# Sorting edges in five blocks of growing width, with the opening count on two engines

## The chip, the cores and the metric

The kernel runs on one core of a Trainium2 chip. The metric is the device time of one execution in microseconds. The kernel before takes 18257.27 us, the median of 3 runs (18254.73 to 18262.56). The core has five engines that matter here: PE (matrix products), DVE (vector work), ACT (scalar functions), POOL (GpSimd, which here issues indirect DMAs) and SP (which issues plain DMAs).

## The reference, cut to what matters

The graph has 12,500 nodes of 96 features and 212,500 edges (`src`, `dst`), the edges sorted by `dst`. Four graph blocks follow one another, each added to `x` behind a layer norm and a ReLU: three layers of graph attention, one layer of edge attention normalised over `src`, two layers of sums over `dst` with two matrix products each, and one mean over `dst`:

```python
h = jnp.maximum(_layernorm(x, axis=-1), 0.0)
x = x + _L0_gnn_ref(h, edge_index, ...)   # softmax over the edges of each dst, 3 layers
x = x + _L1_gnn_ref(h, ..., src, dst)     # softmax over the edges of each src (segment_sum by rows=src)
x = x + _L2_gnn_ref(h, ..., src, dst)     # segment_sum(h_nb[edge_src], edge_dst), twice
x = x + _L3_gnn_ref(h, edge_index, W, b)  # mean over dst
```

The second block sums over `src`, so the kernel first sorts the edges by source itself. Nothing in the reference fixes how; the change concerns this sort alone.

## The kernel before

The nodes lie in NT = 98 tiles of 128. `plan_edge_tiles` runs ahead of everything else. It calls, in order, `constants`, `lists_and_tails`, `load_ends`, `sort_by_source` and `lay_out`; each is one or more phases, and a phase ends in a barrier of all engines, so nothing of the next phase starts before the last engine is through.

The edges lie in SBUF as 128 rows of E_COLS = 1664 columns, edge r * 1664 + c in row r, column c. `b.own_i` holds each edge's source, `b.far_i` its destination.

**load_ends.** SP loads both lists. As soon as `own_i` is there, DVE runs `count_below` (L262): it shifts the source right by 7 bits (L264), casts it to bf16 as `own_tile` (L266), and then, for each j from 1 to 97, counts in each row how many of the 1664 edges have a tile below j (L270, one instruction of 1664 columns with an accumulated output, which the profile shows together with a short read of the accumulator). ACT does nothing in this phase. `Chain` makes DVE wait for each instruction before the next.

**sort_by_source.** A short phase turns the counts into `base`, the place of the first edge of every tile in every row, through two matrix products (L335, L337). The long phase then has three parts that run side by side.

DVE computes the place of every edge, in BLOCKS = 4 blocks of BLOCK_COLS = 416 columns (`sort_block`, L367). A block is a loop of 49 iterations over pairs of node tiles. For each of the two tiles it makes a mask of the edges in that tile (L373), a running sum over the columns that starts from `base` (L379, a scan that writes PSUM), carries the last value on into `base` (L387) and copies the running sum into `place` where the mask is set (L389). After a block it signals `blocks_sorted`. Behind the blocks DVE goes on with a second `count_below` for the destinations (L399), the matching of tiles for PE (L407) and the plan of runs (L420 to L536).

ACT copies, for every step of 26 columns (2 buffers r of 13), the places and the pairs (destination, source) into a small stage (L603, L604). It waits for the block that holds the step, and for the scatters that used the buffer one step earlier. There are SORT_STEPS = 64 steps, 16 to a block.

POOL issues, for each of the 1664 columns, one indirect DMA that scatters 128 pairs of 8 bytes into `edge_pairs` in DRAM (L633), 13 per stage. The phase ends when the last has landed, and the next phase reads `edge_pairs` back.

What follows the sort (layout, normalisation, the four graph blocks) is in phases of its own and is not touched by the change.

Of the kernel before, what the change touches and what calls it, by code (L numbers as in the profile page):

```python
# [24 lines left out]
P = 128  # L25
# [30 lines left out]
BLOCKS = 4  # L56
BLOCK_STEPS = SORT_STEPS // BLOCKS
BLOCK_COLS = E_COLS // BLOCKS
assert BLOCK_STEPS * BLOCKS == SORT_STEPS and BLOCK_COLS <= 512
# [114 lines left out]
def plan_edge_tiles(nc, g, src, dst):  # L174


    with ExitStack() as ctx:
        def sb(name, shape, dt=F32):
            return ctx.enter_context(nc.sbuf_tensor(name, shape, dt))

        def pb(name, shape):
            return ctx.enter_context(nc.psum_tensor(name, shape, F32))

        b = Buffers()
        b.tile_no = sb("tile_no", [P, TB])
# [5 lines left out]
        b.below = sb("below", [E_ROWS, E_COLS], BF16)  # L191

        b.source_count = sb("source_count", [E_ROWS, NT + 1])
# [12 lines left out]
        lay_out(nc, g, b, 1, b.destination_count)  # L206
# [32 lines left out]
def load_ends(nc, g, b, src, dst):  # L239

    with phase(nc, "tails_set", "own_loaded", "far_loaded", "count_steps") as (
            block, tails_set, own_loaded, far_loaded, count_steps):
# [13 lines left out]
        @block.vector  # L256
        def _(dve):
            dve.wait_ge(own_loaded, 32)
            count_below(nc, b, Chain(dve, count_steps), b.own_i, b.own_tile, b.source_count)


def count_below(nc, b, done, ends, node_tile, count):  # L262
# [38 lines left out]
def sort_by_source(nc, g, b):  # L301
# [5 lines left out]
    with ExitStack() as ctx:  # L307
        def sb(name, shape, dt=F32):
            return ctx.enter_context(nc.sbuf_tensor(name, shape, dt))
# [4 lines left out]
        mask = sb("mask", [E_ROWS, 2, BLOCK_COLS], BF16)  # L314
# [38 lines left out]
        running = b.ps_t[0:E_ROWS, :, 0:BLOCK_COLS]  # L353
        nothing = plan.ps_col[0:E_ROWS, 0:BLOCK_COLS]
        with phase(nc, "zero_steps", "masks_ready", "running_ready", "carried", "copy_begun", "placed", "blocks_sorted",
# [8 lines left out]
            def _(dve):  # L364
                Chain(dve, zero_steps)(nc.vector.memset(nothing, 0.0))

                def sort_block(n):  # L367

                    cols = slice(n * BLOCK_COLS, (n + 1) * BLOCK_COLS)
                    begun = n * NT  # L370
                    with dve.Fori(0, NT // 2) as i:
                        for r in range(2):
                            nc.vector.tensor_scalar(  # L373
                                out=mask[:, r, :], in0=b.own_tile[:, cols],
                                scalar1=g.iota[0:E_ROWS, bass.ds(i * 2 + r, 1)],
                                scalar2=None, op0=ALU.is_equal).then_inc(masks_ready, 1)
                        for r in range(2):
                            dve.wait_ge(masks_ready, i * 2 + (begun + r + 1))
                            nc.vector.tensor_tensor_scan(  # L379
                                out=running[:, r, :], data0=mask[:, r, :], data1=nothing,  # L380
                                initial=base[:, bass.ds(i * 2 + r, 1)], op0=ALU.add, op1=ALU.add)\
                                .then_inc(running_ready, 1)
                        for r in range(2):
# [4 lines left out]
                                                  running[:, r, BLOCK_COLS - 1:BLOCK_COLS]).then_inc(carried, 1)  # L388
                            nc.vector.copy_predicated(place[:, cols], mask[:, r, :].bitcast(U16), running[:, r, :])\  # L389
# [210 lines left out]
            def _(act):  # L600
# [5 lines left out]
                for n in range(BLOCKS):  # L606
# [4 lines left out]
                    with act.Fori(max(1, n * BLOCK_STEPS), (n + 1) * BLOCK_STEPS) as i:  # L611
# [1697 lines left out]
```

## Time and profile before

| | |
|---|---|
| median of the runs | 18257.27 us |
| the profiled execution's own time | 18277.13 us |
| its span (first to last instruction) | 18275.4 us |
| busy PE / DVE / ACT / POOL | 48% / 59% / 9% / 55% of the span |
| mean granted TensorE clock | 0.643 |

No engine is busy all the time: the kernel is a sequence of phases with different limits. So the shares over the whole span say little about a phase, and a change is read from the stretch of time in which it lies. Times in the rows are microseconds from the start of the span, unless they are marked as mean ns.

### The profile page before, as it was taken

What the parts mean: (1) busy time and instruction counts of PE and PEld (TensorE: products, weight loads), DVE (VectorE), ACT (ScalarE), POOL (GpSimd) and SP (SyncE); (2) the same over time, 40 slices, a digit from 0 to 9 for tenths busy, and PEclk for the clock granted to TensorE, in tenths of its full rate; (3) what the DMA queues carried; (4) which work ended last, traced back from release to release, by engine and by line L of the source; (5) the groups of instructions that cost most, each with busy time, mean ns of one, the idle gap of its engine ahead of it and who ended that gap; (6) DMA issues with size and microseconds to landing.
All of it is one profiled execution on the core that took longest, in us unless ns stands there. A gap on an engine that the chain in (4) does not pass through costs nothing. (4 is left out here: it accounts for less than half of the span.)

```text
span 18275.4 us, 254484 instructions
## 1 busy us (share of the span) xinstructions
PE 8835.1 (48%) x56921; PEld 6925.0 (38%) x56922; DVE 10749.0 (59%) x22252; ACT 1715.8 (9%) x4211; POOL 10107.0 (55%) x10273
## 2 busy tenths in 40 slices
PE   0005202445444444444454456556466656664666
PEld 0005202444443444434444445555323632461246
DVE  8897003555554555545555566666645764676467
ACT  0000000000000000000000011111132023103310
POOL 0777753777746777737777547777302710460055
PEclk9999995555555555555555566666555865685577
DMA  0000003444433434334433433333488749845984
GB/s 7 1 1 1 1 24 76 105 104 105 104 70 99 104 105 105 103 65 105 104 104 104 81 91 99 99 99 99 94 220 231 228 101 220 245 156 136 220 252 124
DMA packets 1622828, 2006.95 MB, mean 110 GB/s; under 512 B 424249, under 2 KB 1153267, under 8 KB 1622248
## 3 DMA queue, kind: packets, MB, share of 16 engines
q0 software_dynamic: 427520, 861.25, 19.9%
q1 hardware_dynamic: 970140, 732.93, 12.9%
q10 hardware_dynamic: 224784, 409.31, 9.5%
q14 instruction: 346, 2.83, 0.1%
q8 instruction: 38, 0.62, 0.0%
HBM read 1441.41 MB, written 443.43 MB: 103 GB/s over the span
## 5 line engine op out<-in xcount | busy, mean ns | idle before, releaser
L1429 POOL DMA_INDIRECT arena<-gat_table,idx_stage x5280 | 5200.4, 985 | 2380.8 <-issue 1647.2
L2132 POOL DMA_INDIRECT arena<-edge_rows,idx_stage x1488 | 1488.2, 1000 | 3635.7 <-ACT idx_stage L2120 3191.1
L1357 PE MATMUL ps_sum<-arena 128*128 128x100 f32 x14080 | 3066.5, 407 | 502.5 <-DVE arena L1737 414.3
L1357 PEld LDWEIGHTS ps_sum<-arena 128*128 128x128 f32 x14080 | 2904.1, 314 | 570.9 <-issue 570.9
L1352 DVE TENSOR_TENSOR acc<-acc,ps_sum 128x100 f32 x7040 | 1808.4, 257 | 1435.6 <-issue 465.8
L2050 PE MATMUL ps_rows<-arena 128*128 x5280 | 1750.2, 420 | 1195.6 <-issue 841.9
L1313 POOL DMA_INDIRECT arena<-kv_table,idx_stage x1760 | 1757.7, 999 | 763.7 <-issue 563.2
L1544 PE MATMUL ps_dst<-arena 128*128 x5280 | 758.0, 189 | 2621.0 <-DVE arena L1343 2405.4
L633 POOL DMA_INDIRECT edge_pairs<-pair_stage,place_stage x1664 | 1599.2, 961 | 719.3 <-issue 506.2
L2014 DVE CAST acc<-ps_rows 128x1152 bf16<-128x1152 f32 x660 | 896.1, 1358 | 1447.7 <-PE ps_rows L2050 1447.7
L1544 PEld LDWEIGHTS ps_dst<-arena 128*128 128x128 bf16 x5280 | 549.4, 104 | 2939.6 <-issue 2787.5
L2153 PE MATMUL ps_sum<-arena 128*128 128x96 bf16 (+1 forms) x22320 | 1287.3, 230 | 702.7 <-DVE acc L2186 638.8
L2153 PEld LDWEIGHTS ps_sum<-arena 128*128 128x128 bf16 x22320 | 1231.2, 113 | 759.3 <-DVE acc L2186 694.3
L2050 PEld LDWEIGHTS ps_rows<-arena 128*128 128x128 bf16 x5280 | 549.2, 104 | 2396.1 <-issue 2324.4
L1847 PE MATMUL ps_query<-arena 128*128 x3536 | 821.9, 427 | 989.9 <-DVE arena L1343 989.9
L1592 DVE TENSOR_TENSOR arena<-arena 128x32 f32<-128x32 f32 x660 | 131.3, 199 | 1798.7 <-DMA arena<-arena 1720.4
L1847 PEld LDWEIGHTS ps_query<-arena 128*128 128x128 f32 x3536 | 769.7, 330 | 1026.8 <-issue 1026.8
L2175 DVE TENSOR_TENSOR arena<-ps_iota,arena 128x2560 bf16<-128x2560 f32 x372 | 1050.6, 2824 | 12.7
L2019 ACT ACTIVATE acc<-ps_rows 128x1152 bf16<-128x1152 f32 x660 | 746.5, 1131 | 1786.0 <-PE ps_rows L2050 1786.0
L1329 DVE TENSOR_TENSOR arena<-ps_iota,dloc 128x1024 f32<-128x1024 f32 x660 | 801.2, 1214 | 1.0
L543 PE MATMUL run_ps_edges<-run_far_match,run_own_match 128*98 128x98 bf16 x1664 | 187.7, 288 | 1236.4 <-DVE run_far_match L407 1236.4
L1474 ACT ACTIVATE arena<-arena 128x32 f32<-128x32 f32 x660 | 150.2, 228 | 5377.4 <-DVE arena L1343 4479.6
(299 smaller groups left out, 9897.1 us busy)
## 6 DMA issues: line engine op xcount, KB each, us to landing
edge_rows<-acc SPq DMA_DIRECT2D x660, 592.0 KB, 5.4
arena<-arena SPq DMA_DIRECT2D x660, 400.0 KB
dloc_rows<-dloc_row_dram ACTq DMA_DIRECT2D x889, 256.0 KB
acc<-dloc_row_dram ACTq DMA_DIRECT2D x672, 256.0 KB
arena<-gat_table,idx_stage POOLq DMA_INDIRECT x5280
arena<-kv_table,idx_stage POOLq DMA_INDIRECT x1760
edge_pairs<-pair_stage,place_stage POOLq DMA_INDIRECT x1664, 2.1
arena<-edge_rows,idx_stage POOLq DMA_INDIRECT x1488
```

Source lines behind the costliest of these rows:

```text
L633: nc.gpsimd.indirect_dma_start(out=g.edge_pairs[:, :], out_offset=bass.IndirectOffsetOnAxis(ap=place_stage[:, r, k:k + 1], axis=0), in_=pa ...
L1313: nc.gpsimd.indirect_dma_start(out=ring[:, r, k, 0:width], out_offset=None, in_=table[:, :], in_offset=bass.IndirectOffsetOnAxis(ap=g.idx_ ...
L1352: done(nc.vector.tensor_tensor(sums, sums, part, ALU.add))
L1357: last = nc.tensor.matmul(ps_sum[:, k // 4, (k % 4) * P:(k % 4) * P + width], onehot[:, r, k, :], rows[:, r, k, 0:width], start=True, stop ...
L1429: nc.gpsimd.indirect_dma_start(out=g.gat_ring[:, r, k, :], out_offset=None, in_=g.gat_table[:, :], in_offset=bass.IndirectOffsetOnAxis(ap= ...
L1544: last = nc.tensor.matmul(ps_dst[:, k:k + 1], g.gat_onehot_t[:, r, k, :], g.alpha_parts[:, bass.ds(node_tiles[k], 1)], start=True, stop=True)
L1847: last = nc.tensor.matmul(ps_query[:, r, k // 4:k // 4 + 1, (k % 4) * D:(k % 4 + 1) * D], g.onehot_t[:, k, :], g.query[:, bass.ds(node_til ...
L2014: return engine_copy(rows[:, r, tiles, 0:DEG], ps_rows[:, tiles, 0:DEG])
L2050: last = nc.tensor.matmul(ps_rows[:, k:k + 1, 0:DEG], g.node_onehot_t[:, r % 2, k, :], g.parts[:, bass.ds(node_tiles[k], 1), :], start=Tru ...
L2132: nc.gpsimd.indirect_dma_start(out=bf16_ring[:, r, k].rearrange("p s w -> p (s w)"), out_offset=None, in_=g.edge_rows[:, :], in_offset=bas ...
L2153: last = nc.tensor.matmul(ps_sum[:, k, 0:end - first], g.run_onehot[:, r % 2, k * RUN + s, :], bf16_ring[:, r, k, s, first:end], start=s = ...
L2175: nc.vector.tensor_tensor(g.run_onehot[:, r % 2], ps_iota.unsqueeze(1).to_broadcast([P, SUPER * RUN, P]), g.run_local[:, r % 2].rearrange( ...
```

## The change

The block widths become a table of steps, (5, 10, 15, 17, 17) steps of 26 columns: 130, 260, 390, 442 and 442 columns. Every instruction of a block works on the block's own width; the buffers take the widest. The count in `load_ends` is split at tile 46. DVE counts tiles 1 to 45 as before. ACT waits until `own_tile` is there and takes tiles 46 to 97 with the Sign of (j - 0.5 - tile), whose sum over the row is (edges below) - (edges not below); DVE turns these 52 sums into counts with one instruction at the end. ACT waits for each of its own instructions before the next. The destination count keeps the old form, all on DVE.

```diff
-BLOCKS = 4
-BLOCK_STEPS = SORT_STEPS // BLOCKS
-BLOCK_COLS = E_COLS // BLOCKS
+ACT_FROM = 46
+BLOCK_STEPS = (5, 10, 15, 17, 17)
+BLOCKS = len(BLOCK_STEPS)
+BLOCK_ENDS = tuple(sum(BLOCK_STEPS[:n]) for n in range(BLOCKS + 1))
+BLOCK_MAX = max(BLOCK_STEPS) * 2 * SORT_COLS
...
+            done(nc.vector.tensor_scalar(out=b.halves[:], in0=g.iota[:], scalar1=-0.5, scalar2=None, op0=ALU.add))
+            count_below(nc, b, done, b.own_i, b.own_tile, b.source_count, ACT_FROM, tiles_ready)
+            dve.wait_ge(signs_summed, NT - ACT_FROM)
+            done(nc.vector.tensor_scalar(out=b.source_count[:, ACT_FROM:NT], in0=b.source_count[:, ACT_FROM:NT],
+                                         scalar1=0.5, scalar2=float(E_COLS // 2), op0=ALU.mult, op1=ALU.add))
+
+        @block.scalar
+        def _(act):
+            act.wait_ge(tiles_ready, 1)
+            for j in range(ACT_FROM, NT):
+                nc.scalar.activation(b.signs[:], b.own_tile[:], ACT.Sign, bias=b.halves[:, j:j + 1], scale=-1.0,
+                                     accum_out=b.source_count[:, j:j + 1]).then_inc(signs_summed, 1)
+                act.wait_ge(signs_summed, j - ACT_FROM + 1)
...
     done(nc.vector.tensor_copy(node_tile[:], b.node_tile_i[:]))
+    if tiles_ready is not None:
+        done.eng.sem_inc(tiles_ready, 1)
...
-    for j in range(1, NT):
+    for j in range(1, end):
...
-                    cols = slice(n * BLOCK_COLS, (n + 1) * BLOCK_COLS)
+                    wide = BLOCK_STEPS[n] * 2 * SORT_COLS
+                    at = BLOCK_ENDS[n] * 2 * SORT_COLS
+                    cols = slice(at, at + wide)
...
-                                out=mask[:, r, :], in0=b.own_tile[:, cols],
+                                out=mask[:, r, 0:wide], in0=b.own_tile[:, cols],
...
-                    with act.Fori(max(1, n * BLOCK_STEPS), (n + 1) * BLOCK_STEPS) as i:
+                    with act.Fori(max(1, BLOCK_ENDS[n]), BLOCK_ENDS[n + 1]) as i:
```

The scan, the carry and the masked copy are cut to `wide` in the same way.

## Rows read from the trace of the kernel before

**Rows 1.** By stretch: busy PE, PEld, DVE, ACT, POOL; then clock, DMA share, GB/s.

```profile
244.20:457.30 213.10, 0.00 (x0) 0.00 (x0) 185.86 (x392) 0.35 (x2) 1.41 (x3) 1.00 0.00 0
457.30:2564.00 2106.70, 413.51 (x2678) 373.29 (x2678) 1218.16 (x1957) 43.13 (x256) 1598.99 (x1664) 1.00 0.02 1
2564.00:18275.00 15711.00, 8420.46 (x54239) 6550.81 (x54239) 9155.79 (x19697) 1671.42 (x3954) 8499.99 (x8589) 0.58 0.49 127
```

**Rows 2.** POOL's waits before 2600 us: for whom, total us, times, longest.

```profile
POOL edge_pairs L633 <- ACT pair_stage L604: 213.1, 2, 212.8
```

**Rows 3.** One line's instructions, 457 to 1107 us, then 2000 to 2570 us (ns min/median/max).

```profile
L633 POOL DMA_INDIRECT edge_pairs<-pair_stage,place_stage x513: 955/962/1164, 458.5 to 1106.2; - x171
...
L633 POOL DMA_INDIRECT edge_pairs<-pair_stage,place_stage x447: 955/962/972, 1999.2 to 2563.2; - x149
```

**Rows 4.** Timeline of the opening count: start, us, engine, line, instruction.

```profile
49.33 1.03 DVE L266 CAST edge_own_tile<-edge_node_tile_i 128x1664 bf16<-128x1664 int32 x1
...
50.65 1.89 DVE L270 TENSOR_SCALAR_CACHE_REDUCE below<-edge_own_tile 128x1664 bf16<-128x1664 bf16 x1
...
52.58 1.89 DVE L270 TENSOR_SCALAR_CACHE_REDUCE below<-edge_own_tile 128x1664 bf16<-128x1664 bf16 x1
...
237.66 0.08 DVE L270 DVE_READ_ACCUMULATOR below<-edge_own_tile 128x1 f32 x1
```

**Rows 5.** Groups of ACT instructions by line and shape: busy us, mean ns.

```profile
L1978 ACT ACTIVATE arena<-acc 128x4704 bf16<-128x4704 f32 x12 | 49.5, 4123 | 10.9 <-DVE acc L1986 10.9
...
L1483 ACT ACTIVATE arena<-arena 4x1 f32<-4x1 f32 x66 | 13.4, 202 | 1318.5 <-DVE arena L1665 1318.5
...
L1123 ACT ACTIVATE spread<-spread,eps 128x98 f32<-128x98 f32 x4 | 1.5, 377 | 19.3 <-DVE spread L1107 19.3
...
L1158 ACT ACTIVATE spread<-spread 128x98 f32<-128x98 f32 x2 | 0.6, 285 | 86.9 <-DVE spread L1147 86.9
```

**Rows 6.** Timeline from the first block to the first scatter.

```profile
243.25 1.28 ACT L603 ACT_TABLE_LOAD   x1 [243.25 <-PEq L113]
...
249.06 0.56 DVE L373 TENSOR_SCALAR mask<-edge_own_tile,iota 128x416 bf16<-128x416 bf16 x2 [0.44 <-DVE place L389]
...
253.40 0.57 DVE L373 TENSOR_SCALAR mask<-edge_own_tile,iota 128x416 bf16<-128x416 bf16 x2 [0.43 <-DVE place L389]
...
457.29 0.21 ACT L603 ACTIVATE place_stage<-place 128x13 int32<-128x13 f32 x1 [212.75 <-DVEq L393]
457.41 0.21 ACT L604 ACTIVATE pair_stage<-pairs 128x26 int32<-128x26 int32 x1
...
458.53 1.16 POOL L633 DMA_INDIRECT edge_pairs<-pair_stage,place_stage  x1 [212.80 <-ACT pair_stage L604]
```

**Rows 7.** Groups of DVE instructions by line and shape: busy us, mean ns.

```profile
L379 DVE TENSOR_TENSOR_SCAN ps_t<-mask,base,run_ps_col 128x416 f32<-128x416 bf16 x392 | 401.7, 1069 | 0.0
...
L2064 DVE TENSOR_SCALAR arena<-acc,part_no 128x1024 bf16<-128x1024 bf16 x663 | 316.3, 477 | 9.9 <-DMA acc<-dloc_row_dram 9.8
...
L389 DVE COPY_PREDICATED place<-mask,ps_t 128x416 f32<-128x416 uint16 x392 | 237.5, 606 | 0.0
L1618 DVE TENSOR_TENSOR_SCAN arena<-arena 80x128 f32<-80x128 bf16 x528 | 218.1, 442 | 11.7
...
L373 DVE TENSOR_SCALAR mask<-edge_own_tile,iota 128x416 bf16<-128x416 bf16 x392 | 123.3, 355 | 83.7 <-DVE place L389 83.3 <-DVE run_ps_col L365 0.4
...
L778 DVE CAST dloc<-ps_t 128x128 bf16<-128x128 f32 x28 | 7.8, 280 | 0.0
```

**Rows 8.** Timeline where DVE's plan of runs ends.

```profile
1107.88 1.03 DVE L264 TENSOR_SCALAR edge_node_tile_i<-far_i 128x1664 int32<-128x1664 int32 x1 [0.30 <-DVE place L389]
...
1962.21 0.41 DVE L534 TENSOR_SCALAR run_run_row_i<-run_run_row 128x496 int32<-128x496 f32 x1
```

**Rows 9.** Busy time by stretch while the lists load, and behind the scatters.

```profile
80.00:100.00 20.00, 0.00 (x0) 0.00 (x0) 19.65 (x21) 0.00 (x0) 0.00 (x0) 1.00 0.00 0
...
2700.00:2800.00 100.00, 11.88 (x52) 7.42 (x52) 38.89 (x84) 0.00 (x0) 26.48 (x28) 0.61 0.29 76
```

More of the change, by code:

```diff
@@ L55 @@
 E_SLOTS = E_ROWS * E_COLS
-BLOCKS = 4
-BLOCK_STEPS = SORT_STEPS // BLOCKS
-BLOCK_COLS = E_COLS // BLOCKS
-assert BLOCK_STEPS * BLOCKS == SORT_STEPS and BLOCK_COLS <= 512
+ACT_FROM = 46
[3 more added lines that the diff above has]
+BLOCK_MAX = max(BLOCK_STEPS) * 2 * SORT_COLS
+assert BLOCK_ENDS[-1] == SORT_STEPS and BLOCK_MAX <= 512
 LAST_COLS = E - (E_ROWS - 1) * E_COLS
@@ L191, in plan_edge_tiles @@
         b.below = sb("below", [E_ROWS, E_COLS], BF16)
+        b.signs = sb("signs", [E_ROWS, E_COLS], BF16)
+        b.halves = sb("halves", [P, P])
         b.source_count = sb("source_count", [E_ROWS, NT + 1])
@@ L239, in load_ends @@
 def load_ends(nc, g, b, src, dst):
-    with phase(nc, "tails_set", "own_loaded", "far_loaded", "count_steps") as (
-            block, tails_set, own_loaded, far_loaded, count_steps):
+    with phase(nc, "tails_set", "own_loaded", "far_loaded", "count_steps", "tiles_ready",
+               "signs_summed") as (
+            block, tails_set, own_loaded, far_loaded, count_steps, tiles_ready, signs_summed):
         @block.gpsimd
@@ L258, in _, with count_below @@
             dve.wait_ge(own_loaded, 32)
-            count_below(nc, b, Chain(dve, count_steps), b.own_i, b.own_tile, b.source_count)
-def count_below(nc, b, done, ends, node_tile, count):
+            done = Chain(dve, count_steps)
+            done(nc.vector.tensor_scalar(out=b.halves[:], in0=g.iota[:], scalar1=-0.5, scalar2=None, op0=ALU.add))
[10 more added lines that the diff above has]
+                act.wait_ge(signs_summed, j - ACT_FROM + 1)
+def count_below(nc, b, done, ends, node_tile, count, end=NT, tiles_ready=None):
     done(nc.vector.tensor_scalar(out=b.node_tile_i[:], in0=ends[:], scalar1=P.bit_length() - 1,
@@ L313, in sort_by_source @@
         base = sb("base", [E_ROWS, NT])
-        mask = sb("mask", [E_ROWS, 2, BLOCK_COLS], BF16)
+        mask = sb("mask", [E_ROWS, 2, BLOCK_MAX], BF16)
         place = sb("place", [E_ROWS, E_COLS])
@@ L352, in sort_by_source @@
         plan = run_plan_buffers(nc, ctx)
-        running = b.ps_t[0:E_ROWS, :, 0:BLOCK_COLS]
-        nothing = plan.ps_col[0:E_ROWS, 0:BLOCK_COLS]
+        running = b.ps_t[0:E_ROWS, :, 0:BLOCK_MAX]
+        nothing = plan.ps_col[0:E_ROWS, 0:BLOCK_MAX]
         with phase(nc, "zero_steps", "masks_ready", "running_ready", "carried", "copy_begun", "placed", "blocks_sorted",
@@ L379, in sort_block @@
                             nc.vector.tensor_tensor_scan(
-                                out=running[:, r, :], data0=mask[:, r, :], data1=nothing,
+                                out=running[:, r, 0:wide], data0=mask[:, r, 0:wide], data1=nothing[:, 0:wide],
                                 initial=base[:, bass.ds(i * 2 + r, 1)], op0=ALU.add, op1=ALU.add)\
@@ L387, in sort_block @@
                             nc.vector.tensor_copy(base[:, bass.ds(i * 2 + r, 1)],
-                                                  running[:, r, BLOCK_COLS - 1:BLOCK_COLS]).then_inc(carried, 1)
-                            nc.vector.copy_predicated(place[:, cols], mask[:, r, :].bitcast(U16), running[:, r, :])\
+                                                  running[:, r, wide - 1:wide]).then_inc(carried, 1)
+                            nc.vector.copy_predicated(place[:, cols], mask[:, r, 0:wide].bitcast(U16), running[:, r, 0:wide])\
                                 .then_inc(placed, 1)
```

## The prediction

> **What bounds the kernel now.** I read the busy time by stretch first, then the waits of POOL, then the timeline at the two seams. The reader is to see this. From 457.3 to 2564 us POOL is busy 1599 of 2107 us while PE, DVE and ACT have idle time [rows 1]; its scatters come at (1106.2 - 458.5) / 512 = 1.265 us apiece at the start of this stretch and (2563.2 - 1999.2) / 446 = 1.2646 us at its end [rows 3], so the stretch is 1664 x 1.2656 = 2106 us of issue and nothing else. The only long wait of POOL in the sort is one of 212.8 us for the first stage of ACT [rows 2], and ACT waited as long for the first block of DVE [rows 6]. Ahead of the scatters there is thus a chain on DVE alone: the opening count, 50.65 to 237.74 us [rows 4], a short turn to `base`, then block 0, 244.2 to 457.3 us, in which POOL has next to nothing to do [rows 1]. The end of the sort is (first scatter) + 2106 us. Whatever brings the first scatter forward is gained in full if POOL never runs dry afterwards; whatever DVE does behind the first block is free, as its plan ends at 1962.6 us [rows 8], 600 us ahead of the last scatter.
>
> **The opening count.** Before, the count of one tile has a period of 52.58 - 50.65 = 1.93 us; 97 of them are 187.1 us, to 237.74 [rows 4]. After, DVE keeps 45: 86.8 us. In front comes one instruction of 128 x 128 (`halves`), which I price at 0.3 us by the 280 ns of the 128 x 128 cast [rows 7]; so `own_tile` is ready at 50.36 + 0.3 = 50.7 us, and DVE would be through at about 51.0 + 86.8 = 137.8.
>
> ACT takes 52 tiles from 50.75 us. ACT instructions of 98 and of 4704 elements take 285 and 4123 ns [rows 5], a slope of 3838 / 4606 = 0.833 ns; the form with a bias from memory takes 377 at 98, so 92 more [rows 5]. At 1664: 377 + 1566 x 0.833 = 1682 ns. What the trace does not show is ACT's accumulated output and its wait for its own instruction. Low end: DVE's period exceeds its main instruction by only 43 ns for both (1.929 - 1.886), giving 1.725 us a tile. High end: a whole smallest ACT instruction (202 ns, [rows 5]) plus 45, giving 1.93. Nearest is ACT's own small instruction, started 0.09 us before the last one ends as the 0.21 us ones at 457.29 and 457.41 do [rows 6]: 0.12 + 0.04 = 0.16, so 1.84 us. 52 x 1.84 = 95.7, to 146.5; with the correction on DVE (0.3) 146.8 us. ACT, not DVE, ends the count, by 9 us. **Saving 237.7 - 146.8 = 90.9 us**; 96.6 at the low price, 86 at the high one.
>
> What could cover or spoil this: the destination list still loads, but the DMA share is 0.00 from 80 us on [rows 9], so its wait does not end the phase. ACT is idle before 243 us, and a table load costs 1.28 us and ran ahead of ACT's wait (at 243.25, the stage at 457.29) [rows 6]; the one for Sign should run the same way, under the 50 us of loading, and costs 1.3 us if not. On ACT's queue nothing stands behind the new waits in this phase; DVE's final wait holds the barrier, which is the 9 us counted.
>
> Here the Trainium skill speaks against the edit. In this trace the count does 1664 columns in 1886 ns on DVE [rows 4], about one column per 1.04 ns behind a fixed part, and ACT by the rows above would do them in 1682. The Trainium skill, ScalarE: Activation LUTs, section "Rules for kernel authors", says that cheap functions belong on VectorE, up to about three times faster per element in bf16. By that rule ACT's 52 tiles would last longer than the whole count before; the mechanism is rival C.
>
> **Block 0.** Before, one pair of tiles takes 253.40 - 249.06 = 4.34 us [rows 6]; 213.1 / 49 = 4.35 [rows 1]. A pair issues two masks, two scans, two carries and two masked copies. From 416 columns to 130 only the part by column goes. The scan: 1069 ns at 416 and 442 at 128 columns with 80 rows in SBUF [rows 7] gives 2.18 ns; taking the same fixed 200 as for two cycles a column gives 2.08, which I use (it saves less). The masked copy: 606 ns; a fixed part like that of the cast (280 at 128 columns [rows 7], some 150 fixed) leaves 1.04 ns a column. The mask: 1024 columns take 477 ns in the same form, 416 take 355 or, in the undisturbed pairs (0.56 for two overlapped), about 320 [rows 6, 7]; slope 0.26. So a pair loses 2 x (2.08 + 1.04 + 0.26) = 6.76 ns for each column, 1.93 us for 286 columns, and takes 2.41 us. 49 x 2.41 = 118 us. **Saving 213 - 118 = 95 us.** With the scan's 2.18 it is 97.7. On the other side: masks that save nothing, or the sequencer holding short instructions back, which I bound at 0.2 us a pair, leave 85.
>
> **Does POOL run dry then?** Block 0 feeds 130 scatters: 130 x 1.2656 = 164.5 us. Block 1 (260 columns) takes 49 x (4.35 - 156 x 0.00676) = 161.5 us; but while POOL runs, DVE's pairs last (1107.58 - 457.5) / 147 = 4.42 instead of 4.35 [rows 6, 8], so 165 us. It is a tie: POOL may wait 0 to 2 us, 8 if the fixed part of a pair is larger than I think. I take 1. Then blocks 2 to 4: 49 x 4.24 = 208 us against 260 x 1.2656 = 329 us of scatters; 49 x 4.60 = 225 against 494; 225 against 559. No dry spell. All blocks together last 941 us instead of 863, five fixed parts instead of four; DVE begins 91 us earlier, so the destination count begins about 13 us earlier than at 1107.9, the plan ends near 1950, and the scatters end at 2564 - 185 = 2379: the added 78 us have 430 us of cover. The ACT stages are the same 128, the scatters the same 1664, in the same order.
>
> A second rule is worth weighing. POOL's period is 1.265 us both while DVE makes masks and long after [rows 3]. The Trainium skill, SBUF — State Buffer, section "SBUF: two separate sides", says that a VectorE instruction in a two-port mode locks GpSimd out while it writes descriptors. The change runs 392 masks beside the scatters where 294 ran; by that rule 98 x 0.33 = 32 us of the gain would go. By the row nothing does, and I count nothing.
>
> **Sum.** 90.9 + 95 - 1 = 185 us. The profiled execution would go from 18277.1 to 18092 us. It lies 19.9 us above the median of the runs, in the 15,711 us behind the sort as far as the trace can tell, since the sort is a count of equal periods; I subtract the same 185 from the median: 18257.3 - 185 = **18072 us**, 1.0% less.
>
> **The rivals.**
>
> *A. Only part arrives: ACT's count is dear or the narrow block keeps its cost.* For it: neither an accumulating ACT instruction nor a 130-column scan is in the trace. Against it: both slopes rest on two rows. If ACT needs 2.3 us a tile, the count ends at 50.75 + 120 = 171 and saves 67; if block 0 gains only 80, block 1 needs about 173 us against 164.5, another 8. 67 + 80 - 8 = 139 us: 18118 us.
>
> *B. The rest answers back.* The granted clock is 1.00 up to the scatters' end and 0.61 in 2700 to 2800 us, 0.58 in the mean afterwards [rows 1, 9]. PE now idles some 430 us ahead of the layout, not 600. If the clock were already down at its lower level there, PE's 12 us in that stretch [rows 9] would grow by less than 12 us; a small change of rhythm in the 15,711 us behind (0.1% of it is 16 us) may come on top, of either sign. 18072 + 25 = 18097 us, or 18050.
>
> *C. Slower.* ACT's sum of signs is the slow unit: with 95 from block 0 in hand, the kernel is slower once the count ends later than 237.7 + 94, that is from (331.7 - 51) / 52 = 5.4 us a tile. If summing made each column cost four of ACT's column times, a tile would take 4 x 0.833 x 1.664 + 0.3 = 5.85 us, the count would end at 50.75 + 304.2 + 0.3 = 355, 117.5 us late: 117.5 - 94 = 23 us slower, 18280 us. For it there is only that the accumulating form is unseen; against it are 4123 ns for 4704 elements, 0.88 ns each all in [rows 5]. The Trainium skill's rule above (ScalarE: Activation LUTs, "Rules for kernel authors") would give 3 x 1.886 = 5.66 us a tile and 18271 us; the row on ACT's own instructions disagrees.
>
> *D. The change does nothing.* If ACT started only behind DVE's share (the hand-over stands in DVE's queue before the counting, so I see no way) the count would last 87 + 96 = 183 us and save 5: 18158 us.
>
> **How the numbers follow.** The forecast with its own range, 18055 to 18090: 0.78. A: 0.10. B beyond that range: 0.07. C: 0.02. D: 0.02; something unseen, 0.01. For 8 in 10: the savings known from rows run from 86 + 85 - 8 = 163 to 97 + 98 = 195, that is 18062 to 18094; with B's rhythm on both ends, 18050 to 18100. A time within 0.2% (37 us) of before is about what a measurement cannot tell from no change. Faster than that: everything but C and the unseen, 0.96; within it: C at 23 us slower lies inside that bound, so 0.02; slower: 0.02, for C at over 6.2 us a tile and for a cost I have not named.
>
> **What would show it.** Count: ACT busy from 50.8 to about 146, a period of 1.84 us, DVE through near 138. Block 0: first mask near 153, pairs of 2.41 us, first scatter near 273 (458.5 - 186). One wait of POOL of some 1 us at its 131st scatter, none later; scatter period 1.265 still; last scatter near 2378. DVE's plan ending near 1950. Behind the sort, the stretch to the end stays 15,711 us within 20. Wrong would be: a first scatter later than 300 us, a wait of more than 10 us at the 131st, or a tail that moves by more than 25 us.

## The result and the profile after

The changed kernel takes 18110.89 us (median of 4 runs, 18106.67 to 18115.70) against 18256.00 us of the kernel before beside it (18253.07 to 18262.56): ratio 0.992 [0.9903, 0.9937], 145 us less. The forecast was 18072 with a range of 18050 to 18100: the change gains, but 39 us less than forecast, and the time lies outside the range. The profiled execution took 18115.7 us, its span is 18113.6.

**The opening count** in the changed kernel's timeline (start, us, engine, line, instruction); it answers to [rows 4]:

```profile
50.30 1.68 ACT L275 ACTIVATE signs<-edge_own_tile,halves 128x1664 bf16<-128x1664 bf16 x1 [36.66 <-DVEq L286]
...
50.61 1.89 DVE L290 TENSOR_SCALAR_CACHE_REDUCE below<-edge_own_tile 128x1664 bf16<-128x1664 bf16 x1
51.89 0.19 ACT L275 ACTIVATION_READ_ACCUMULATOR signs<-edge_own_tile,halves 128x1 f32 x1
52.11 1.68 ACT L275 ACTIVATE signs<-edge_own_tile,halves 128x1664 bf16<-128x1664 bf16 x1
...
137.30 0.08 DVE L290 DVE_READ_ACCUMULATOR below<-edge_own_tile 128x1 f32 x1
...
144.03 0.19 ACT L275 ACTIVATION_READ_ACCUMULATOR signs<-edge_own_tile,halves 128x1 f32 x1
144.33 0.19 DVE L268 TENSOR_SCALAR source_count<-source_count 128x52 f32<-128x52 f32 x1 [6.94 <-ACT signs L275]
```

One tile costs ACT 52.11 - 50.30 = 1.81 us: 1.68 for the sum of signs and 0.19 for a read of the accumulator, which overlap by 0.09. DVE is through at 137.4, ACT at 144.2; DVE then waits 6.94 us for ACT, as the idle time in the last row says.

**Block 0 and the seam to the scatters**, in the same timeline; it answers to [rows 6]:

```profile
153.60 0.42 DVE L395 TENSOR_SCALAR mask<-edge_own_tile,iota 128x130 bf16<-128x130 bf16 x2 [0.45 <-DVE place L411]
153.98 0.87 DVE L401 TENSOR_TENSOR_SCAN ps_t<-mask,base,run_ps_col 128x130 f32<-128x130 bf16 x2
...
155.31 0.29 DVE L411 COPY_PREDICATED place<-mask,ps_t 128x130 f32<-128x130 uint16 x1
156.03 0.42 DVE L395 TENSOR_SCALAR mask<-edge_own_tile,iota 128x130 bf16<-128x130 bf16 x2 [0.43 <-DVE place L411]
...
271.45 1.16 POOL L655 DMA_INDIRECT edge_pairs<-pair_stage,place_stage  x1 [118.93 <-ACT pair_stage L626]
```

A pair of tiles takes 156.03 - 153.60 = 2.43 us. Then come POOL's scatters of the whole sort (duration in ns min/median/max, first and last start; below it what POOL waited for: us, times), and, in a second view, POOL's waits before 2400 us (total us, times, longest); they answer to [rows 2, 3]:

```profile
L655 POOL DMA_INDIRECT edge_pairs<-pair_stage,place_stage x1664: 954/958/1704, 271.4 to 2374.7; - x185
```

```profile
POOL edge_pairs L655 <- issue: 506.7, 1662, 0.3
POOL edge_pairs L655 <- ACT pair_stage L626: 119.2, 2, 118.9
```

POOL waits for ACT twice, 118.9 us for block 0 and 0.3 us once more, at the 131st scatter. There is no dry spell. The last scatter starts at 2374.7 instead of 2563.2 us [rows 3]: the head of the kernel, up to the last scatter, gained **188.5 us**.

**Where 27 us of that went.** From the start of the last scatter to the end of the span it was 18275.4 - 2563.2 = 15712.2 us; it is 18113.6 - 2374.7 = 15738.9. Cutting both kernels by phase puts the loss into the three passes of `gat_edges` (the edges of the attention layers in the first graph block; a pass walks 22 chunks of 80 gathers) and hardly anywhere else: the pass over the second block's attention takes 2359 us before and 2362 after, and the stretch from the end of the third pass to the end of the span is 7784.4 and 7782.6. In these rows (stretch, its length, POOL's busy time in the gathers alone with their count, clock, DMA share, GB/s) the three passes of the kernel before, and then of the changed one:

```profile
3025.00:5431.00 2406.00, 1730.86 (x1760) 0.51 0.41 100
5552.00:7957.00 2405.00, 1731.66 (x1760) 0.51 0.41 100
8078.00:10491.00 2413.00, 1737.88 (x1760) 0.51 0.40 100
```

```profile
2839.00:5248.00 2409.00, 1736.87 (x1760) 0.51 0.40 100
5368.00:7791.00 2423.00, 1744.58 (x1760) 0.51 0.40 99
7912.00:10331.00 2419.00, 1744.13 (x1760) 0.51 0.40 99
```

The clock is 0.51 in all six, so it is not the clock. The passes last 27 us longer in sum, and POOL's gathers are busy 25 us longer. The page's groups (busy us, mean ns) say the same, and its third part (packets, MB) has one more line that moved. Of the kernel before and then of the changed one:

```profile
q14 instruction: 346, 2.83, 0.1%
...
L1429 POOL DMA_INDIRECT arena<-gat_table,idx_stage x5280 | 5200.4, 985 | 2380.8 <-issue 1647.2
```

```profile
q14 instruction: 403, 3.30, 0.1%
...
L1451 POOL DMA_INDIRECT arena<-gat_table,idx_stage x5280 | 5225.6, 990 | 2382.3 <-issue 1662.6
```

The same 5280 gathers, whose code the diff does not touch, cost 990 instead of 985 ns. The instruction queue fetched 57 packets more. A packet is 3.30 MB / 403 = 8.2 KB; counted by pass it is 105, 104, 104 packets before and 124, 123, 123 after.

### The profile page after: what moved, and what is told of

It reads as the page before. It is cut to its first block and busy times, and to the rows that moved or that the text cites. A ratio compares the mean times of both kernels' runs of the same rounds, so it can differ in the third digit from the quotient of the medians.

```text
span 18113.6 us, 255423 instructions
## 1 busy us (share of the span) xinstructions
PE 8858.6 (49%) x56921; PEld 6945.8 (38%) x56922; DVE 10699.5 (59%) x22542; ACT 1807.6 (10%) x4315; POOL 10127.3 (56%) x10273
## 5 line engine op out<-in xcount | busy, mean ns | idle before, releaser
L1335 POOL DMA_INDIRECT arena<-kv_table,idx_stage x1760 | 1759.2, 1000 | 766.2 <-issue 563.5
L1351 DVE TENSOR_TENSOR arena<-ps_iota,dloc 128x1024 f32<-128x1024 f32 x660 | 802.0, 1215 | 1.0
```

What stands on the lines that cost most here:

```text
L1335: nc.gpsimd.indirect_dma_start(out=ring[:, r, k, 0:width], out_offset=None, in_=table[:, :], in_offset=bass.IndirectOffsetOnAxis(ap=g.idx_ ...
```

## The experiments

The first theory came from the packets. The change shortens DVE's program ahead of the passes by 79 instructions (PE's, POOL's and SP's are as long as before, ACT's is 117 longer). In the compiled program an instruction takes 64 bytes, so a packet is as large as 128 of them, and DVE's loop of 463 instructions in the three passes now begins at 34, 22 and 10 within such a piece instead of 113, 101 and 89. (These lengths and places come from the compiled programs, not from a trace.) Each comparison below is against the kernel before on the same chip; the passes' lengths are in us.

**Restoring DVE's place.** 79 one-column memsets at the end of DVE's plan, 430 us ahead of the last scatter, where DVE has time:

```diff
                 dve.sem_inc(run_given, 1)
+                for k in range(79):
+                    nc.vector.memset(b.below[:, k:k + 1], 0.0)
```

> The changed kernel with 79 one-column memsets more at the end of DVE's plan of runs, where DVE has over 400 us to spare: they move DVE's later instructions in its program back to the place (in steps of 128 instructions of 64 bytes) that they have in the kernel before, and do nothing else. The first scatter should start near 271.4 us and the last near 2374.7 us as in the changed kernel, under every theory. Theory D (the loss behind the sort comes from where DVE's gat_edges loop of 463 instructions lies, seen as instruction fetches): the fetches go from 123-124 back to about 105 per gat_edges phase, the stretch behind the last scatter goes back to 15,712 us or less, and the time falls from 18111 to about 18070 us. Theory A (ACT's program is the one that lies badly) and theory S (the earlier start itself, or the clock, costs the tail): fetches and time stay, 18111 us.

Measured: 18087.85 against 18270.99 us, 0.9899 [0.9882, 0.9915], 183 us less. Passes 2403.9, 2406.6, 2406.2; 105, 104, 104 packets. Its page:

```profile
q14 instruction: 347, 2.84, 0.1%
...
L1453 POOL DMA_INDIRECT arena<-gat_table,idx_stage x5280 | 5194.4, 984 | 2382.4 <-issue 1655.3
```

79 instructions more, and the gain over the kernel before is 183 us instead of 145: the gathers are back at 984 ns. The intervals of the two ratios overlap, so the medians alone don't settle it; the three passes of the profiled executions, 34 us shorter in sum, point the same way, and so does the kernel before with 49 memsets, below.

**Restoring ACT's place instead**, by 11 small copies:

```diff
+                for k in range(11):
+                    nc.scalar.activation(b.signs[:, k:k + 1], b.own_tile[:, k:k + 1], ACT.Copy)
                 for n in range(BLOCKS):
                     act.wait_ge(blocks_sorted, n + 1)
```

> The changed kernel with 11 one-column copies more on ACT ahead of its wait for block 0, which lasts over 100 us: they move ACT's later instructions to the place modulo 128 that they have in the kernel before. Theory D: no effect, 18111 us, 123-124 instruction fetches per gat_edges phase. Theory A: 105 fetches per phase and about 18070 us. Theory S: 18111 us.

Measured: 18120.78 us, 0.9918 [0.9902, 0.9935]. Passes 2408.9, 2413.0, 2416.3; 124, 123, 123 packets. ACT's place is not it.

**The loss without the change.** 49 memsets at the same point of the kernel before, which put its loops at 34, 22, 10:

> The kernel before, with its four equal blocks and its whole count on DVE, and 49 one-column memsets more at the end of DVE's plan of runs, where DVE has 600 us to spare: they put DVE's gat_edges loops modulo 128 where the changed kernel has them. Theory D: 123-124 instruction fetches per gat_edges phase in place of 104-105, and 30 to 43 us slower than before, near 18292 us, with an unchanged sort (first scatter 458.5 us). Theories A and S: as before, 18256 us, 105 fetches.

Measured: 18306.02 against 18270.99 us, 1.0019 [1.001, 1.0029]: 35 us slower, with the sort as it was (first scatter 457.7, last 2561.1). Passes 2407.0, 2419.3, 2416.1. Its page:

```profile
q14 instruction: 403, 3.30, 0.1%
...
L1431 POOL DMA_INDIRECT arena<-gat_table,idx_stage x5280 | 5218.0, 988 | 2383.9 <-issue 1661.3
```

So the loss has nothing to do with the sort's work or its time. It comes with the length of DVE's program.

**Each half of the change alone**, DVE's place restored in both. The split count with four blocks of 416:

```diff
-BLOCK_STEPS = (5, 10, 15, 17, 17)
+BLOCK_STEPS = (16, 16, 16, 16)
```

> The split count alone, four blocks of 416 columns, with 100 one-column memsets at the end of DVE's plan of runs so that DVE's gat_edges loops lie as in the kernel before. The first scatter should come at 458.5 - 93 = 365 us. Theory D: the gain of the sort arrives whole, 18256 - 93 = 18163 us. Theories A and S: some of it is lost behind the sort, 18175 to 18205 us.

Measured: 18176.64 against 18270.99 us, 0.9946 [0.993, 0.9963], 94.4 less; last scatter 2469.5, 93.7 earlier.

The five blocks with the whole count on DVE:

```diff
-            count_below(nc, b, done, b.own_i, b.own_tile, b.source_count, ACT_FROM, tiles_ready)
...
+            count_below(nc, b, Chain(dve, count_steps), b.own_i, b.own_tile, b.source_count)
```

> The five growing blocks alone, the whole count on DVE as before, with 107 one-column memsets at the end of DVE's plan of runs so that DVE's gat_edges loops lie modulo 128 as in the kernel before. The first scatter should come at 458.5 - 94 = 364.5 us, with POOL's wait at its 131st scatter under 1 us. Theory D (only the place of DVE's gat_edges loops costs the tail): 104-105 instruction fetches per gat_edges phase, tail as before, 94 us faster than before: about 18177 us where before is 18271. Theory W (the wider blocks or the five loops cost something behind the sort, or on POOL): 18185 us or more.

Measured: 18172.0 against 18266.42 us, 0.9948 [0.9932, 0.9965], 94.4 less; last scatter 2469.4. The halves add up: 94.4 + 94.4 = 188.8, against 183.1 for both with DVE's place restored, and 188.5 in the head.

**Other places, to part place from packets.** 54 memsets in the changed kernel put the loops at 88, 76, 64:

> The changed kernel with 54 one-column memsets at the end of DVE's plan of runs: DVE's three gat_edges loops start at 88, 76 and 64 modulo 128. Good so far were 113, 101 and 89, bad 34, 22 and 10. Theory D with a threshold (a loop of 463 instructions stands in one more piece of 128 from some start on): the first phase has 105 fetches and 2404 us, the third 123 fetches and 2413 to 2418 us, the second either; 18095 us to 18115 us in all. Theory G (one good place for the whole program, whatever the loop): all three phases alike.

Measured: 18101.48 against 18266.42 us, 0.9909 [0.9892, 0.9925]. Passes 2401.2, 2410.6, 2419.4, with 105, 103 and 103 packets. 20 memsets put them at 54, 42, 30:

> The changed kernel with 20 one-column memsets at the end of DVE's plan of runs: DVE's gat_edges loops start at 54, 42 and 30 modulo 128, in the bad stretch by theory D but with the extra fetch at another instruction of the loop. If the extra fetch costs because it falls beside the softmax scans of the fifth group of gathers (POOL's fifth group went from 10.9 to 11.4 us): 123-124 fetches still, and another group late, or less lost, 18080 to 18115 us. If the cost is the same wherever the fetch falls: 18115 us, the fifth group late again.

Measured: 18104.97 us, 0.9911 [0.9894, 0.9928]. Passes 2417.9, 2411.2, 2408.1; 124, 123, 123 packets. Both results speak against my first theory. In the run with 54 memsets three passes with the same code and the same packets differ by 18 us (by 8 in the kernel before), so the number of fetches is not the cause; only the place is left.

The kernel with 54 memsets (loops at 88, 76, 64) shows what happens, because a good and a bad pass stand in one trace. Timeline of POOL's 39th gather of a chunk of 80, first in its first pass, then in its second:

```profile
3513.96 0.94 POOL L1453 DMA_INDIRECT arena<-gat_table,idx_stage  x1 [0.30 <-issue]
...
3514.38 0.94 DVE L1761 TENSOR_TENSOR arena<-arena 128x768 f32<-128x768 f32 x1
...
6039.95 0.95 DVE L1761 TENSOR_TENSOR arena<-arena 128x768 f32<-128x768 f32 x1
6040.02 1.70 POOL L1453 DMA_INDIRECT arena<-gat_table,idx_stage  x1 [0.30 <-issue]
```

L1761 is the product of rows and weights (L1759 in the changed kernel), the longest instruction of DVE in these passes that reads both of its operands from SBUF. In the good pass the gather starts 0.42 us ahead of it and lasts 0.94 us. In the bad one the product has started 0.07 us earlier, and the gather lasts 1.70. DVE's instruction lasts the same in both.

**Moving the product.** If that is the mechanism, a short memset ahead of the product must change the gathers. The first two have it at the sixth product and, as a control, at the ninth (`g_ == 8`):

```diff
                         soft(c, (g_, 0))
+                        if g_ == 5 and not isinstance(c, int):
+                            nc.vector.memset(ps_misc[:, 256:480], 0.0)
                         if stage3:
```

> The changed kernel in its bad place, with one memset of 224 columns of PSUM (some 0.25 us of DVE) in the chunk loop of gat_edges, at its sixth group of edges, between the one-hot and the message product. It does no work. In the bad phases the 7th gather of POOL's fifth group takes 1.70 us where the product begins 0.07 us ahead of it, and 0.94 us where the product begins 0.42 us behind it. Theory H (POOL is held while the product runs if the product begins first, and a shift of DVE by a few tenths decides it): with the product later, the 7th gather falls back towards 1.0 us, the fifth group of gathers from 11.4 to 10.9 us, and the kernel becomes faster although DVE has more to do: 18085 to 18100 us where the changed kernel has 18111. Theory F (the instruction fetches themselves cost the time): the fifth group stays at 11.4 us and the time at 18111 us, or 5 us per phase more, 18125.

Measured: 18141.95 against 18261.44 us, 0.9933 [0.9917, 0.995]; passes 2417.5, 2421.1, 2417.9.

> The same memset, in the same loop of the changed kernel, so the same length and place of DVE's program, but at the ninth group of edges. Theory H: it does not move the product at the fifth group of gathers, which stays at 11.4 us; 18111 us, unless it brings about or ends a collision of its own at its own place, which would show there. Theory F: as the run before it.

Measured: 18145.68 us, 0.9936 [0.992, 0.9953]; passes 2418.7, 2418.0, 2422.1. I had aimed beside it: the product that meets the 39th gather is the fifth (`g_ == 4`), not the sixth. Against the kernel before they gain 26 and 29 us less than the changed kernel does; the second block's attention, where no memset runs, takes most of it (2389.8 and 2379.7 us against 2361.5), and DVE's program is three instructions longer there. On the product and the gather they say nothing.

The same memset at the fifth product:

> The changed kernel with the same memset of 224 columns of PSUM as in the two runs before (there ahead of the sixth and of the ninth product of a chunk), now ahead of the fifth product, the one that stands at 45.0 us into a chunk and beside which the slow 39th gather lies (1.42 to 1.49 us against 1.05 to 1.10 in a good pass). DVE's program is as long as in those two, so the places of its loops are equal (34, 23, 12 within the pieces of 128), and they are what it is compared with: 11.31/11.13/11.27 and 11.39/11.10/11.41 us for the fifth group of 8 gathers in the three passes. Theory H (a gather that is issued just behind the start of that product is held by it): the product now starts 0.2 to 0.3 us later, the gather gets ahead of it, the fifth group falls to 10.95 or less in all three passes, a chunk by 0.3 us, a pass by some 7 us, and the kernel lies 10 to 20 us below the two controls, at 18120 to 18135 us. Theory F (the late gather comes from the short stops of DVE's own instruction stream, whatever stands beside it): the fifth group stays at 11.1 to 11.4, the time at 18140 to 18150. If the gather behind it (the 40th) is held in turn, the group stays and the 40th's mean rises from about 1.0 to 1.3 us; that would speak for H with the delay too long or too short.

Measured: 18159.67 against 18273.28 us, 0.9937 [0.992, 0.9954]; passes 2423.5, 2418.3, 2422.9. The fifth group of gathers got worse in all three passes (11.76, 11.30, 11.58 us against 11.31, 11.13, 11.27 and 11.39, 11.10, 11.41), where I had expected it to get better. Its timeline says why:

```profile
3518.75 1.96 POOL L1451 DMA_INDIRECT arena<-gat_table,idx_stage  x1 [0.30 <-issue]
3518.81 0.24 DVE L1757 MEMSET ps_misc<- 128x224 f32 x1
3518.96 0.94 DVE L1761 TENSOR_TENSOR arena<-arena 128x768 f32<-128x768 f32 x1
```

The memset moved the product by 0.15 us only, to 0.21 us behind the gather's start, and the gather is held there too, for longer: 1.96 us. So a second memset, ahead of the first:

```diff
+                            nc.vector.memset(ps_wide[:, P:512], 0.0)
                             nc.vector.memset(ps_misc[:, 256:480], 0.0)
```

> As the run before (one memset of 224 PSUM columns ahead of the fifth product of a chunk), with a second memset, of 384 PSUM columns, right ahead of the first. What the run before showed: there the product began 0.21 us behind the start of the 40th gather of the chunk, and that gather lasted 1.96 us instead of 0.94; in all traces a gather that starts while such a product of two SBUF inputs runs, or up to 0.2 us ahead of it, ends some 0.9 us behind the product's end, and one that starts 0.3 us or more ahead of the product lasts 944 ns. The second memset should move the product on by 0.25 to 0.35 us, to about 0.5 us behind the gather's start. Theory H (the gather is held only if the product starts before some point about 0.2 us into it): the 1.96 us gather falls to 0.95 us, the next one, which starts some 0.8 us behind the product's start, takes 1.00 to 1.10; the fifth group falls from 11.76/11.30/11.58 to 10.6 to 10.95 us in all three passes, a chunk by 0.5 us, a pass by 8 to 15 us, although DVE has more to do and its program is longer; the kernel lies at 18115 to 18140 us against 18160. Theory F (DVE's own stops or the added work make the gathers late, wherever the product stands): the group stays above 11.3 and the time at 18160 or above.

Measured: 18098.83 against 18261.18 us, 0.991 [0.9893, 0.9926]. With more work on DVE the kernel is 49 us faster, each taken against its own kernel before (162.3 less instead of 113.6); in the profiled executions the three passes are 23 us shorter in sum:

```profile
3510.86 0.94 POOL L1452 DMA_INDIRECT arena<-gat_table,idx_stage  x1 [0.31 <-issue]
3510.95 0.38 DVE L1758 MEMSET ps_iota<- 128x384 f32 x1
3511.33 0.24 DVE L1759 MEMSET ps_misc<- 128x224 f32 x1
3511.48 0.94 DVE L1763 TENSOR_TENSOR arena<-arena 128x768 f32<-128x768 f32 x1
3512.11 1.12 POOL L1452 DMA_INDIRECT arena<-gat_table,idx_stage  x1 [0.30 <-issue]
```

The product now starts 0.62 us behind the gather, and the gather lasts 0.94 us; the next one ends 0.81 us behind the product's end and pays 0.18. The 39th and 40th gathers together fell from 2.64, 2.73, 2.67 us (means in the three passes) to 2.26, 2.30, 2.21. The pages of the run with one memset and of the run with two:

```profile
L1451 POOL DMA_INDIRECT arena<-gat_table,idx_stage x5280 | 5232.9, 991 | 2389.5 <-issue 1661.4
...
L1335 POOL DMA_INDIRECT arena<-kv_table,idx_stage x1760 | 1787.1, 1015 | 764.1 <-issue 560.7
```

```profile
L1452 POOL DMA_INDIRECT arena<-gat_table,idx_stage x5280 | 5216.0, 988 | 2380.1 <-issue 1649.9
...
L1335 POOL DMA_INDIRECT arena<-kv_table,idx_stage x1760 | 1758.2, 999 | 764.4 <-issue 563.3
```

Theory H (the product holds the gather) holds at the gather it was made for, but the fifth group fell short of the 10.6 to 10.95 us expected: 11.18, 11.42, 10.72. The 39th is still held in 7, 8 and 6 chunks of 20, where it was 16, 5 and 11, and the 33rd and 34th, which meet the product before it, in 29 of 60 where it was 27. More than half of the gain lies elsewhere, in the second block's attention (L1335, 1787 to 1758 us busy, its pass 2387.6 to 2359.5), where the two kernels differ only in where DVE's loop lies. The traces show gathers held there too, by another instruction: DVE's comparison at L1351, 1.22 us long, which in this pass has both operands in SBUF. With one memset 128 gathers end 0.81 to 0.83 us behind its end and last 57 us longer than 944 ns each in sum; with two memsets it is 26 gathers and 11 us. The runs at the sixth and ninth product have 135 and 134 such gathers, the other eleven traces 21 to 28. How the place of the loop brings this about is not shown; there is no run for that part.

**A better version.** Six blocks of (4, 6, 13, 17, 17, 7) steps, ACT from tile 48, and 54 memsets that put the loops at 113, 101, 89:

```diff
-ACT_FROM = 46
-BLOCK_STEPS = (5, 10, 15, 17, 17)
+ACT_FROM = 48
+BLOCK_STEPS = (4, 6, 13, 17, 17, 7)
```

> A version meant to beat both: six blocks of 4, 6, 13, 17, 17 and 7 steps (104, 156, 338, 442, 442, 182 columns), the count split at tile 48 in place of 46, and 54 one-column memsets at the end of DVE's plan of runs so that DVE's gat_edges loops lie modulo 128 as in the kernel before. The count should end at 141.4 us (50 ACT tiles of 1.805 us against 47 of DVE's of 1.929), block 0 last 49 x 2.25 = 110 us in place of 119, block 1 49 x 2.66 = 130.5 us against 104 scatters of 1.2656 = 131.6 us, so no dry spell; first scatter near 260 us. Theory D: 12 us less than the changed kernel in DVE's old place (18088 us): 18076 us. If block 1 and 2 are late, POOL waits up to 5 us and the gain halves.

Measured: 18072.6 against 18266.42 us, 0.9893 [0.9877, 0.991]: 193.8 us less, the largest gain of all by the medians, though its interval overlaps that of the five blocks with 79 memsets; 10 to 12 us of earlier scatters were meant to be the difference. The first scatter starts at 259.6, the last at 2364.9; passes 2405.3, 2402.2, 2403.3; POOL still has but two waits for ACT, of 110.2 us in sum.

## Why the prediction missed

**The count: right.** Forecast 1.84 us a tile on ACT and DVE waiting 9 us for it; it is 1.81 and 6.94. With the correction it ends at 144.5 instead of 237.7: a saving of 93.2 us where I had 90.9. The Trainium skill's rule against this edit (ScalarE: Activation LUTs, "Rules for kernel authors": cheap functions on VectorE, up to about three times faster per element in bf16) ties that figure to instructions with one source in VectorE's 4x mode. DVE's counting instruction shows no such advantage: 1.89 us for 1664 columns, where ACT's takes 1.68, or 1.81 with the read. So the 5.66 us a tile that rival C names by that rule did not apply here.

**Block 0: right.** 2.43 us a pair where I had 2.41, first scatter at 271.5 where I had 273, the wait at the 131st scatter 0.3 us where I had 1, the last scatter at 2374.7 where I had 2378. 188.5 us against 185. Either half alone gave 94 us.

**Rivals A, C and D: out.** A 2.3 us tile, a 5.85 us tile or a count that is not shared would show in the first fence. What came true is nearest to rival B, "the rest answers back", but not by its cause. I gave it 25 us at most and a chance of 0.07: less than 12 us from PE's clock and "a small change of rhythm" of 16 us, for which I named no mechanism. The clock is 0.58 behind the sort both before [rows 1] and after; all of the loss is rhythm.

**The step that failed** is the last one of the sum: that the 15,711 us behind the sort stay within 20. The sum put the effect there at nothing, for no other reason than that the diff does not touch it. It moved by 26.7 us in the profiled executions, beyond the 25 that I had named as wrong. In its place the runs showed POOL's gathers held longer by DVE, 25 us in the three passes. The 39 us of the miss are: 3.5 that the head did better, 26.7 of the tail, and about 15 because I subtracted from the median while the profiled execution of before lay 19.9 us above it and that of after 4.8 above its own. The first two are 23; with the last it is 38. The prediction subtracted from the median although it had put those 19.9 us into the part behind the sort; the traces don't show where they went.

**Its cause.** POOL's gathers are held by DVE instructions that need SBUF at the same moment, above all by the product, and the change altered how often. The chain, with what each link rests on:

- A gather is held until the product has ended. Of the 255 gathers over 1.3 us in the changed kernel's three passes, 253 end 0.82 us behind the end of an L1759. All 14 traces, 73,920 gathers, sorted by the start of the nearest product minus the gather's own start (some of the rows):

```
product starts (us)   gathers   median ns   over 1.3 us
-1.0 to -0.9            2015       944          0
-0.8 to -0.7             792      1004          0
-0.3 to -0.2             732      1505        732
-0.1 to  0.0            1250      1697       1244
 0.1 to  0.2             189      1852        173
 0.2 to  0.3             909       944         45
 0.3 to  0.4            1402       945        242
 0.4 to  0.5            2321       944          0
 0.5 to  0.6             417       944         69
```

 Where nothing else is near, a tenth of a microsecond around 0.2 decides between nothing and 0.9 us more. The rows at 0.3 and at 0.5 look like exceptions and are not: in all 322 gathers over 1.3 us that start 0.3 us or more ahead of the product, one of DVE's scans with two SBUF operands (L1640) begins within 0.2 us of the gather's start, and the product follows the scan without a break. The gather then waits for both and lasts 2.05 to 2.67 us. So what I wrote before the last run, that 0.3 us are enough, is true only where no such scan stands ahead. The runs with one and two memsets show the hold as cause, not only as company.
- The bad passes have more such gathers: 226 over 1.3 us in the three passes before, 255 after, 231 with DVE's place restored, 242 in the kernel before with DVE's place spoilt. What these last beyond 944 ns each is 168 us before and 199 after, 31 more; the shorter gathers give 6 back, which makes the 25 us. The number alone does not order the runs: the one with 54 memsets has 260 and shorter passes.
- That is the whole loss: over all 42 passes of the 14 traces the length of a pass follows the busy time of its gathers with a slope of 1.05 and a correlation of 0.98, since POOL leads these passes.
- DVE's place sets it: the run with 79 memsets took the loss away and the one with 49 put it into the kernel before, with the sort's work unchanged in both. How it does so, the traces show in part. A chunk of the first pass before, and one of the second pass after, from the fourth product of the chunk to the gather beside the fifth (DVE and POOL, cut):

```profile
3691.37 0.95 DVE L1737 TENSOR_TENSOR arena<-arena 128x768 f32<-128x768 f32 x1
...
3693.61 1.86 DVE L1352 TENSOR_TENSOR acc<-acc,ps_sum 128x100 f32 x5 [0.32 <-DVE acc L1352]
...
3697.20 0.95 POOL L1429 DMA_INDIRECT arena<-gat_table,idx_stage  x1 [0.30 <-issue]
3697.25 0.48 DVE L1343 TENSOR_SCALAR arena<-dloc_rows,part_no 128x1024 bf16<-128x1024 bf16 x1
...
3698.46 0.95 POOL L1429 DMA_INDIRECT arena<-gat_table,idx_stage  x1 [0.30 <-issue]
3698.78 0.95 DVE L1737 TENSOR_TENSOR arena<-arena 128x768 f32<-128x768 f32 x1
```

```profile
6044.06 0.95 DVE L1759 TENSOR_TENSOR arena<-arena 128x768 f32<-128x768 f32 x1
...
6049.76 0.48 DVE L1365 TENSOR_SCALAR arena<-dloc_rows,part_no 128x1024 bf16<-128x1024 bf16 x1
6049.91 1.14 POOL L1451 DMA_INDIRECT arena<-gat_table,idx_stage  x1 [0.30 <-issue]
...
6051.29 0.95 DVE L1759 TENSOR_TENSOR arena<-arena 128x768 f32<-128x768 f32 x1
6051.36 1.70 POOL L1451 DMA_INDIRECT arena<-gat_table,idx_stage  x1 [0.30 <-issue]
```

 Before, DVE stops once on the way (0.32 us idle at L1352, where 0.14 is usual) and takes 7.41 us from product to product; after, it has no such stop there and takes 7.23. So the mask comes earlier, gets ahead of the 38th gather and holds it to 1.14 us; the 39th starts 0.19 us later, the product 0.18 us sooner, and a gather that was 0.32 us ahead is now 0.07 us behind. A packet of the instruction queue comes behind such a stop, in nine of ten cases by 0.4 to 1.4 us. In the 36 passes of the twelve traces without a memset ahead of the fifth product, 16 have a packet between the two products (7.40 to 7.60 us from one to the other, by the medians), the other 20 have none (7.23 to 7.24). The 39th gather lasts over 1.3 us in 48 of 320 chunks with it and in 177 of 400 without, the 38th over 1.1 us in none and in 172. It is thus not how many packets there are but where in the loop they fall. The 38th, 39th and 40th gathers of the chunks last 197.6 us in sum before and 223.3 after: 25.7 us more, which is the whole loss; what the other 77 of a chunk gain and lose cancels.

The Trainium skill, SBUF — State Buffer, "SBUF: two separate sides", says that VectorE and GpSimd share a port pair as an exclusive lock, which a VectorE instruction with two SBUF inputs also takes against GpSimd work that reads SBUF; the gather reads its indices there. The traces agree: the products hold gathers. The prediction took up this section with its other half alone, the two-port mode, and at the sort's masks alone; there counting nothing was right, as the scatters sum to 1597 us against 1599 before. It left out the half on two SBUF inputs and did not go on to the 5280 gathers behind the sort, where that half decides. The page also says that whichever starts first gets the pair for the whole instruction and the other fully blocks. By the starts that the trace records it is otherwise: a gather that starts up to 0.2 us ahead of the product is still held, and a product that starts 0.4 us into a gather neither waits for its end nor lengthens (all 9240 products last 0.92 to 1.00 us).

**What stays open.** Whether the fetch of instructions makes the stop. The stops (0.17 to 0.36 us) and the packets move together with the loop's place, but no run here takes the stops away or moves them alone; that they decide is read from the traces, and only DVE's place and the product's start were moved by experiment. By medians the place is worth 35 (kernel before) and 38 us (changed kernel), by the profiled passes 18 and 34; that difference is unexplained too.

## What to carry to other kernels

Count what a change does to the length of each engine's program, not only to its work: a loop far behind the edit gained or lost 0.2% here, and such a difference must be taken out (pad to the same place, or run several paddings) before a small gain is read. Where POOL issues indirect DMAs beside a DVE instruction that reads two SBUF operands, look at the start of one against the other, and at the DVE instruction ahead of it: moving the product by 0.4 us made the three passes 23 us shorter here, although it took more work. A rule on a shared port is to be applied to every phase in which the two engines meet, also to those that the diff does not touch.

## What the runs showed of the hardware

- An indirect gather of POOL lasts 944 ns alone and ends 0.82 us behind the end of DVE's two-operand instruction that holds it: up to 1.97 us behind one product, up to 2.67 us where a scan and the product follow one another.
- What counts is where the operands lie. DVE's comparison at L1351 leaves the gathers at 944 ns with one operand in PSUM (1217 ns, in the three passes) and holds them with both in SBUF (1224 ns, in the second block's attention).
- A bf16 DVE instruction with one SBUF operand, 0.48 us for 1024 columns, holds a gather as well: above, the mask at 6049.76 ends at 6050.24, and the gather 0.81 us later. The same section of the Trainium skill names a two-port mode of VectorE as the other form that takes the lock.
- The sum of signs with its accumulated output runs at ACT's ordinary speed (1.68 us for 1664 columns, as [rows 5] gave), plus a read of 0.19 us; DVE's read is 0.08 us.
- Placement alone moved the gain of the changed kernel from 183 to 145 us, each against the kernel before on its own chip, and the old kernel from 18271 to 18306 us on one chip.
